# Asking earlier for the first five tiles' rows and the second and third tile's matrices, on one SyncE queue

## The chip, the cores and the metric

The kernel runs on one core of one Trainium2 chip. The metric is device microseconds of one execution. Five engines run their own instruction streams: TensorE (PE, matrix products), VectorE (DVE), ScalarE (ACT), GpSimd (POOL) and SyncE (SP), which here only issues DMAs and waits. SP's DMAs go to one queue (q1 in the profile), GpSimd's indirect DMAs to another (q0), and both are served by the same 16 DMA engines.

## The reference, cut to what matters

Sixteen images are cut into 36 patches each, embedded, and joined with 77 text rows, which gives 16 batches of 113 tokens of width 256. A Mamba2 block follows, then a mixture of eight experts in which each token goes to its two best.

```python
h = _L0_tok_ref(x, tok_W, tok_b, tok_pos_embd)            # patches @ W.T + b + pos
h = jnp.concatenate([h, txt], axis=1)                     # (16, 113, 256)
h = h + attn(layernorm(h))                                # layer norm, in-projection, scan, gate, out-projection
# h = h + ffn(layernorm(h)), ffn with E=8 experts, F=1024:
logits = einsum('bsd,ed->bse', tgt, Wr) + br
top_v, top_i = jax.lax.top_k(logits, 2);  top_w = softmax(top_v)
hid = relu(einsum('bsd,efd->bsef', tgt, W1) + b1)
o   = einsum('bsef,edf->bsed', hid, W2) + b2              # weighted by top_w, summed over the two experts
return layer_norm(tgt + tgt2, gamma, beta)
```

## The kernel before

The program has three stages. First the embedding and the projections; then **turns**, one per batch with a lead and a tail (`TURNS` is `range(-2, 22)`), in which each engine does its part of batch n-2 to n+2: scan, gate, out-projection, normed rows `hn_all`, routing; last the **tiles**, 36 of them, each 128 rows of one expert. In the turns GpSimd scatters every normed row to its place in `xg` (one region for each expert, in DRAM), so that a tile is 128 rows of `xg` in a row. The place and the expert of the first eight tiles (`EARLY`) are worked out after the first batches; VectorE writes them to `early_at` and `early_slot`, and `early_done` tells it. Their rows are there when `placed_early` has its full count.

For tile i SyncE loads: `load_first_weights(i)`, the first matrix of its expert with bias (1028 KB) into one of three buffers `w1[i % 3]`; and `load_rows(i)`, the rows `xrow` (129.5 KB in packets of 1036 B) and the expert's second bias to 128 partitions, `brow` (128 KB in packets of 1024 B), each in one of eight buffers, of which the first five lie in memory that nothing else uses. Both read the expert's number with a `value_load` from SBUF into a register of SyncE, `load_rows` also the place. The eight second matrices `w2` (1024 KB each) stay in SBUF: five are loaded in turns 1 to 5, two (`w2[2]`, `w2[1]`) in turn 15 and the last (`w2[0]`) in turn 16, since gate and scan buffers lie where they go. `keep_rows(b)`, at the end of turn b+2, stores batch b's `hn_all` and `h_all` rows to DRAM with four DMAs, 224 KB and 2 KB together.

An engine's instructions are issued in the order in which they are written, and SyncE's stand around the change as follows (before the change): turn 14 `w1[0]`, rows of tiles 0 and 1, `keep_rows(12)`; turn 15 `w2[2]`, `w2[1]`, `w1[1]`, `keep_rows(13)`; turn 16 `w2[0]`, `w1[2]`, `keep_rows(14)`; turn 17 `keep_rows(15)`; behind the turns the rows of tiles 2, 3 and 4; then for i from 3: `w1[i]` as soon as tile i-3's hidden rows are out, and the rows of tile i+2.

TensorE does the first tiles' work within the last turns: `turn_x(0)` (a transpose of the rows) in turn 15, `first_product(0)` and `turn_x(1)` in turn 16, `first_product(1)` and `turn_x(2)` in turn 17, behind them the rank products of the last batches, and in turn 18

```python
pe.wait_ge(early_done, 1)
pe.wait_ge(w2_in, 16 * EXPERTS)      # all eight second matrices
second_product(0)                    # begins with a value_load
```

and behind the turns `count`, `first_product(2)`, `turn_x(3)`, `second_product(1)`. From there the loop of tiles runs first product, transpose of the next, second product of the last. `turn_x(i)` waits for `x_in`, `first_product(i)` for `w1_in`. ScalarE and VectorE take half of each tile's hidden rows out of PSUM (L946, L1304), ScalarE scales the result (L933), VectorE adds the bias (L1311), and GpSimd adds it to `acc` in DRAM with an indirect DMA (L1627), once the stores of `keep_rows` have all landed (`kept`). `load_first_weights`, `load_rows` and `load_second_weights` issue at L394, L403 and L404, and L408.

Of the kernel before, what the change touches and what calls it, by code (L numbers as in the profile page):

```python
# [38 lines left out]
X_FIRST = 5  # L39
X_LEAD = 2  # L40
W1_RING = 3
# [33 lines left out]
def build(nc, d, out):  # L75
    with ExitStack() as ctx:
# [225 lines left out]
        def due(b):  # L302

            return 0 <= b < BATCH
# [22 lines left out]
        def _(sp):  # L327
# [33 lines left out]
            def store_decays(part):  # L361
                sp.wait_ge(dec_ev, part + 1)
                sp.dma_start(dec_dram[part * P // 2:(part + 1) * P // 2, :], dec_t[part][:, :]).then_inc(dec_out, 16)

            def load_decays(b):
                sp.wait_ge(dec_out, 16 * (b // (BATCH // 2) + 1))
                if b >= DEC_RING:
                    sp.wait_ge(scan_done, b - DEC_RING + 1)
                at = dec_dram[b * HEADS:(b + 1) * HEADS, :].rearrange("h t -> (h t)").unsqueeze(0)
                sp.dma_start(decs[b % DEC_RING][:, :], at.to_broadcast([P, HEADS * LEN])  # L370
                             ).then_inc(dec_in[b % DEC_RING], 16)

            def keep_rows(b):
                sp.wait_ge(hn_done, b + 1)
                for rows in (slice(0, SPREAD), slice(SPREAD, LEN)):
                    to = slice(b * LEN + rows.start, b * LEN + rows.stop)
                    sp.dma_start(acc[to, :], hn_all[rows, hcols(b)]).then_inc(kept, 16)
                    sp.dma_start(h_dram[to, :], h_all[rows, cols(b)]).then_inc(kept, 16)

            def slot_of(i):  # L380
                return (early_slot, i) if i < EARLY else (tile_slot, i - EARLY)

            def load_first_weights(i):
                if i < W1_RING:

                    sp.wait_ge(xs_mm, BATCH)
                    sp.wait_ge(s_mm, BATCH)
                else:
                    sp.wait_ge(h_ev_act, i - W1_RING + 1)
                    sp.wait_ge(h_ev_dve, i - W1_RING + 1)  # L390
                slots, at = slot_of(i)
                e = sp.value_load(slots[0:1, at:at + 1], min_val=0, max_val=EXPERTS - 1)
                src = d["w1"][bass.ds(e, 1), :, :].rearrange("e p n -> (e p) n")
                sp.dma_start(w1[i % W1_RING][:, :], src).then_inc(w1_in[i % W1_RING], 16)  # L394

            def load_rows(i):
                if i >= X_RING:
                    sp.wait_ge(y_out, 16 * (i - X_RING + 1))
                slots, at = slot_of(i)
                where = early_at if i < EARLY else tile_at  # L400
                e = sp.value_load(slots[0:1, at:at + 1], min_val=0, max_val=EXPERTS - 1)
                first = sp.value_load(where[0:1, at:at + 1], min_val=0, max_val=EXPERTS * REGION) * P
                sp.dma_start(xrow[i % X_RING][:, :], xg[bass.ds(first, P), :]).then_inc(x_in[i % X_RING], 16)  # L403
                sp.dma_start(brow[i % X_RING][:, :], d["b2"][bass.ds(e, 1), :].to_broadcast([P, DIM])  # L404
                             ).then_inc(b2_in[i % X_RING], 16)

            def load_second_weights(e):
                sp.dma_start(w2[:, e, :], d["w2"][e]).then_inc(w2_in, 16)  # L408

            for n in TURNS:  # L410
                if n == -2:
                    store_decays(0)
                if due(n + 2):
                    load_decays(n + 2)
                if n == 1:
                    store_decays(1)
                if 1 <= n < 1 + EXPERTS - W2_LATE:
                    sp.wait_ge(row_ev, BATCH // 2)
                    load_second_weights(EXPERTS - n)
                if n == BATCH - 2:  # L420
                    sp.wait_ge(early_done, 1)
                    load_first_weights(0)
                    sp.wait_ge(placed_early, 16 * TOP * EARLY_BATCHES)
                    load_rows(0)
                    load_rows(1)
                if n == BATCH - 1:
                    sp.wait_ge(scan_done, BATCH)
                    sp.wait_ge(xsd_done, BATCH)
                    sp.wait_ge(dtx_done, BATCH)
                    for e in range(W2_LATE - 1, 0, -1):  # L430
                        load_second_weights(e)
                    load_first_weights(1)
                if n == BATCH:
                    sp.wait_ge(y_mm, BATCH)
                    load_second_weights(0)
                    load_first_weights(2)
                if due(n - 2):
                    keep_rows(n - 2)


            for i in range(2, W1_RING + X_LEAD):
                load_rows(i)
            for i in range(W1_RING, TILES):
                if i == EARLY:
                    sp.wait_ge(table_done, 1)
# [343 lines left out]
        def _(act):  # L789
# [171 lines left out]
            for j in range(COLUMNS):  # L961
                for t, (first, _) in enumerate(TAIL):
                    if j == first:
                        act.wait_ge(tail_shift, t + 1)
                at = slice(j * DIM, (j + 1) * DIM)
                act.activation(u_end[:, at], u_end[:, at], ACT.Identity, bias=back_shift[:, j:j + 1],
                               scale=back_rstd[:, j:j + 1]).then_inc(tail_norm, 1)
# [765 lines left out]
```

## Time and profile before

| | us |
|---|---|
| median of 3 runs | 476.77 |
| lowest, highest | 469.64, 476.92 |
| the profiled execution's own time | 475.01 |
| its span, first to last instruction | 473.2 |
| TensorE busy in it | 424.8 (90%) |
| mean granted TensorE clock, as a share of full speed | 0.951 |

The span plus 1.81 us around it is the profiled execution's time. Times of instructions are counted from the span's start. The turns end and the tiles begin around 185 us; TensorE's last product ends at 440 us.

### The profile page before, as it was taken

To read this page: it belongs to the slowest core of one execution; us is meant where nothing else is said; L and a number is where in the kernel's file an instruction comes from. 1 tells how busy PE (TensorE), PEld (TensorE's weight loads), DVE (VectorE), ACT (ScalarE), POOL (GpSimd) and SP (SyncE) were. 2 spreads that over 40 slices of the span, in tenths; PEclk is the share of its full clock that TensorE was granted. 3 is DMA by queue.
4 is the path that set the end of the run, shared out by engine and by line. 5 is a ranking of instruction groups with operands and counts; after the bars stand their busy time and mean duration, and the time that the engine had idled before them with its cause. 6 is when DMAs were issued, how large, how long until landed. Compare 5 with 4: busy or idle time off the path is not lost.

```text
span 473.2 us, 9216 instructions
## 1 busy us (share of the span) xinstructions
PE 424.8 (90%) x2740; PEld 358.7 (76%) x2740; DVE 270.4 (57%) x970; ACT 176.4 (37%) x589; POOL 148.7 (31%) x119
## 2 busy tenths in 40 slices
PE   5999999999998786999999999999999999999100
PEld 4776566666676675999999999999999999999100
DVE  0685968889889973564343443456743434423086
ACT  1355977777776531122212122122122221221042
POOL 4140012355334553122212112233442221221273
PEclk9978999999999898999999999999999999999755
DMA  8901647745344899789767899767676676532344
GB/s 258 320 28 57 222 152 244 226 117 145 106 129 129 252 408 290 232 247 267 217 164 231 204 243 302 178 209 219 165 242 212 167 230 195 160 101 24 71 128 137
DMA packets 37427, 90.27 MB, mean 191 GB/s; under 512 B 5449, under 2 KB 25065, under 8 KB 31353
## 3 DMA queue, kind: packets, MB, share of 16 engines
q1 hardware_dynamic: 28644, 77.32, 50.9%
q0 software_dynamic: 6864, 10.82, 12.5%
q10 hardware_dynamic: 1872, 1.55, 1.1%
q8 instruction: 24, 0.39, 0.4%
q14 instruction: 23, 0.19, 0.1%
HBM read 73.77 MB, written 15.90 MB: 189 GB/s over the span
## 4 chain that ended last, share of the span: by engine, by line
PE 71%; DVE 11%; POOL 6%; DMA 5%; issue 3%; ACT 3%; SPq 1%; ACTq 0%; DVEq 0%; POOLq 0%
PE bank L717 26%; PE bank L703 26%; POOL xg L1605 5%; PE bank L558 3%; PE bank L541 3%; PE bank L640 2%; PE bank L485 2%; DMA xrow<-xg 2%; PE bank L521 2%; PE bank L690 2%; DMA acc<-yrow,xrow 2%; PE bank L629 1%; PE bank L533 1%; DVE gm L1124 1%; DVE stats L1511 1%
## 5 line engine op out<-in xcount | busy, mean ns | idle before, releaser
L703 PEld LDWEIGHTS bank<-xcol,w 128*128 128x128 f32 x1152 | 134.0, 192 | 2.1 <-issue 0.3
L703 PE MATMUL bank<-xcol,w 128*128 128x128 f32 x1152 | 134.7, 275 | 0.3 <-DVE rank L1222 0.2
L717 PE MATMUL bank<-w,hcol 128*128 x576 | 131.8, 383 | 0.8 <-issue 0.8
L717 PEld LDWEIGHTS bank<-w,hcol 128*128 128x128 f32 x576 | 107.9, 192 | 14.3 <-issue 0.8
L1627 POOL DMA_INDIRECT acc<-yrow,xrow x36 | 56.0, 1555 | 188.6 <-DVE yrow L1311 119.5
L1304 DVE TENSOR_SCALAR hcol<-bank,w 128x128 f32<-128x128 f32 x144 | 40.5, 344 | 81.8 <-PE bank L703 81.7
L933 ACT ACTIVATE yrow<-bank,rate 128x256 f32<-128x256 f32 x36 | 17.1, 475 | 146.3 <-PE bank L717 146.3
L946 ACT ACTIVATE hcol<-bank,w 128x128 f32<-128x128 f32 x144 | 41.1, 368 | 53.4 <-PE bank L703 47.0
L1311 DVE SCALAR_TENSOR_TENSOR yrow<-brow,rate,yrow 128x256 f32<-128x256 f32 x36 | 17.4, 484 | 54.9 <-ACT yrow L933 54.9
L1605 POOL DMA_INDIRECT xg<-hn_all,numbers x32 | 36.7, 1148 | 28.6 <-ACT hn_all L891 12.3
L640 PE MATMUL bank<-w_out,yt 128*113 128x256 f32 x128 | 32.1, 395 | 2.1 <-DVE yt L1133 2.0
L1116 DVE TENSOR_TENSOR_SCAN gm<-decs,delta 113x452 f32<-113x452 f32 x32 | 34.0, 1102 | 0.0
L1596 POOL TENSOR_TENSOR rstd<-ve,mhalf 113x1 f32<-113x1 f32 x16 | 15.8, 988 | 56.0 <-DVE ve L1152 55.9
L883 ACT ACTIVATE dtx<-xs,dt_all 113x64 f32<-113x64 f32 x128 | 32.2, 340 | 2.2 <-DVE xs L1061 2.2
L848 ACT ACTIVATE xsd<-xs,consts 113x64 f32<-113x64 f32 x128 | 32.1, 334 | 2.1 <-DVE xs L1061 2.1
L558 PE MATMUL bank<-w_in,nt_all 128*113 128x512 f32 x64 | 30.9, 605 | 0.0
L541 PE MATMUL bank<-nt_all,w_in 128*128 128x452 f32 x64 | 28.8, 573 | 0.0
L640 PEld LDWEIGHTS bank<-w_out,yt 128*113 128x113 f32 x128 | 22.0, 181 | 7.0 <-DVE yt L1133 2.3
L485 PE MATMUL bank<-patch,w_tok 128*128 128x288 f32 x48 | 15.0, 481 | 4.8 <-DMA patch<-in_patch 4.8
L558 PEld LDWEIGHTS bank<-w_in,nt_all 128*113 128x113 f32 x64 | 11.3, 178 | 9.8 <-issue 8.8
L541 PEld LDWEIGHTS bank<-nt_all,w_in 128*128 128x128 f32 x64 | 11.6, 199 | 8.6 <-issue 7.6
L1124 DVE TENSOR_TENSOR gm<-gm,scores 113x904 f32<-113x904 f32 x16 | 17.5, 1093 | 0.0
(153 smaller groups left out, 472.1 us busy)
## 6 DMA issues: line engine op xcount, KB each, us to landing
w<-in_w SPq DMA_DIRECT2D x36, 1028.0 KB, 5.2
w<-in_w SPq DMA_DIRECT2D x8, 1024.0 KB, 7.8
decs<-dec_dram SPq DMA_DIRECT2D x16, 452.0 KB, 4.3
xrow<-xg SPq DMA_DIRECT2D x36, 129.5 KB, 4.3
brow<-in_b SPq DMA_DIRECT2D x36, 128.0 KB, 4.3
h_end<-h_dram POOLq DMA_DIRECT2D x1, 1808.0 KB, 16.6
acc<-hn_all SPq DMA_DIRECT2D x16, 112.0 KB
h_dram<-h_all SPq DMA_DIRECT2D x16, 112.0 KB
```

The source lines that it names most:

```text
L541: mm = pe.matmul(dst[:, 0:GLEN], w_in[:, k, C_Z + c * P:C_Z + (c + 1) * P], nt_all[:, k, at], start=(k == 0), stop=(k == KD - 1))
L558: mm = pe.matmul(bank_x[0:LEN, :], nt_all[:, k, cols(b, LEN)], w_in[:, k, C_X:C_BC], start=(k == 0), stop=(k == KD - 1))
L640: mm = pe.matmul(bank_out[0:LEN, 0:DIM], yt[b % RING][:, k, :], w_out[:, k, :], start=(k == 0), stop=(k == KI - 1))
L703: mm = pe.matmul(dst, w1[i % W1_RING][:, at:at + P], xcol[i % RING][:, k, :], start=(k == 0), stop=(k == KD - 1))
L717: mm = pe.matmul(dst, hcol[i % RING][:, k, :], w2[:, bass.ds(e, 1), k * DIM:(k + 1) * DIM], start=(k == 0), stop=(k == KF - 1))
L848: i = act.activation(xsd[b % 3][:, cols(h, HEAD)], xs[b % RING][:, cols(h, HEAD)], ACT.Copy, scale=rows8[:, 3 * HEADS + h:3 * HEADS + h + 1])
L883: i = act.activation(dtx[b % 3][:, cols(h, HEAD)], xs[b % RING][:, cols(h, HEAD)], ACT.Copy, scale=dt_all[:, b * HEADS + h:b * HEADS + h + 1])
L946: op = act.activation(hcol[i % RING][:, f, :], hidden[i % RING][0][:, f * P:(f + 1) * P], ACT.Relu, bias=b1[:, f:f + 1])
L1116: i = dve.tensor_tensor_scan(gm[b % RING][:, at], decs[b % DEC_RING][0:LEN, at], delta[:, :], 0.0, ALU.mult, ALU.add)
L1304: op = dve.tensor_scalar(hcol[i % RING][:, f, :], hidden[i % RING][1][:, f % 4 * P:(f % 4 + 1) * P], b1[:, f:f + 1], 0.0, ALU.add, ALU.max)
L1605: pool.indirect_dma_start(xg[:, :], bass.IndirectOffsetOnAxis(place_p[:, at:at + 1], 0), hn_p[:, b * XW:(b + 1) * XW], None).then_inc(plac ...
L1627: pool.indirect_dma_start(acc, bass.IndirectOffsetOnAxis(xrow[i % X_RING][:, X_TOKEN:X_TOKEN + 1].bitcast(U32), 0), yrow[i % Y_RING][:, :] ...
```

## The change

SyncE's stream alone is changed. In turn 14 it asks for the rows of tiles 0 to 4 and then for the first matrices of tiles 1 and 2, all behind `w1[0]`; the places where tile 2 to 4's rows (behind the turns), `w1[1]` (turn 15) and `w1[2]` (turn 16) were asked for are gone. Every DMA and every value_load of before is still there, once each. What was behind them in the order of the queue, `keep_rows(12)` to `keep_rows(15)` and `w2[2]`, `w2[1]`, `w2[0]`, is now issued behind three more pairs of row loads and two more matrices, and `w1[3]` follows `keep_rows(15)` directly.

```diff
                     sp.wait_ge(early_done, 1)
                     load_first_weights(0)
                     sp.wait_ge(placed_early, 16 * TOP * EARLY_BATCHES)
-                    load_rows(0)
-                    load_rows(1)
+                    for i in range(X_FIRST):
+                        load_rows(i)
+                    load_first_weights(1)
+                    load_first_weights(2)
                 if n == BATCH - 1:
                     sp.wait_ge(scan_done, BATCH)
                     sp.wait_ge(xsd_done, BATCH)
                     sp.wait_ge(dtx_done, BATCH)
                     for e in range(W2_LATE - 1, 0, -1):
                         load_second_weights(e)
-                    load_first_weights(1)
                 if n == BATCH:
                     sp.wait_ge(y_mm, BATCH)
                     load_second_weights(0)
-                    load_first_weights(2)
                 if due(n - 2):
                     keep_rows(n - 2)
 
 
-            for i in range(2, W1_RING + X_LEAD):
-                load_rows(i)
             for i in range(W1_RING, TILES):
```

## Rows read from the trace of the kernel before

**Rows 1.** The page: TensorE's share, the chain that ended last, by engine

```profile
PE 424.8 (90%) x2740; PEld 358.7 (76%) x2740; DVE 270.4 (57%) x970; ACT 176.4 (37%) x589; POOL 148.7 (31%) x119
PE 71%; DVE 11%; POOL 6%; DMA 5%; issue 3%; ACT 3%; SPq 1%; ACTq 0%; DVEq 0%; POOLq 0%
```

**Rows 2.** Busy time by stretch: engines, granted clock, DMA share, GB/s

```profile
155.00:160.00 5.00, 3.63 (x15) 2.85 (x15) 4.90 (x16) 3.93 (x16) 2.89 (x3) 0.76 0.87 277
...
180.00:185.00 5.00, 1.03 (x10) 0.75 (x8) 1.87 (x9) 0.20 (x1) 0.27 (x1) 0.99 0.93 251
185.00:190.00 5.00, 4.95 (x16) 4.12 (x17) 0.30 (x2) 0.00 (x0) 1.92 (x2) 0.67 0.86 252
...
200.00:240.00 40.00, 40.00 (x276) 37.65 (x276) 19.83 (x85) 9.78 (x35) 9.34 (x6) 1.00 0.83 229
```

**Rows 3.** Timeline of TensorE, turn 17 to tile 2: start, duration, what, idle before

```profile
176.67 3.81 PE L703 MATMUL bank<-xcol,w 128*128 128x128 f32 x32 [0.25 <-DVE rank L1222]
...
183.75 0.44 PE L690 MATMUL bank<-ident,xrow 128*128 128x128 f32 x2 [3.27 <-DMA xrow<-xg]
...
184.05 0.24 PE L672 MATMUL bank<-seen,before 113*113 113x8 bf16 x2
...
185.05 5.32 PE L717 MATMUL bank<-w,hcol 128*128 x16 [0.75 <-issue]
...
190.26 3.82 PE L703 MATMUL bank<-xcol,w 128*128 128x128 f32 x32
```

**Rows 4.** The chain that ended last: a tile's second product at full clock

```profile
194.29 3.46 PE bank L717 x16
```

**Rows 5.** Timeline of SyncE's queue: start and duration of each issue

```profile
152.70 0.38 SPq L394 DMA_DIRECT2D w<-in_w  x1
154.43 0.36 SPq L403 DMA_DIRECT2D xrow<-xg  x1
...
156.63 0.34 SPq L403 DMA_DIRECT2D xrow<-xg  x1
...
159.98 0.84 SPq L408 DMA_DIRECT2D w<-in_w  x2
161.80 0.34 SPq L394 DMA_DIRECT2D w<-in_w  x1
...
166.68 0.36 SPq L408 DMA_DIRECT2D w<-in_w  x1
168.02 0.37 SPq L394 DMA_DIRECT2D w<-in_w  x1
...
175.56 0.38 SPq L403 DMA_DIRECT2D xrow<-xg  x1
...
178.57 0.33 SPq L403 DMA_DIRECT2D xrow<-xg  x1
...
183.30 0.33 SPq L394 DMA_DIRECT2D w<-in_w  x1
```

**Rows 6.** Issues and us to landing, stretches of w1[0]; w2[2]; w1[1]; w2[0]; w1[2]; rows of tile 2

```profile
w<-in_w SPq DMA_DIRECT2D x1, 1028.0 KB, 5.0
...
w<-in_w SPq DMA_DIRECT2D x1, 1024.0 KB, 8.0
...
w<-in_w SPq DMA_DIRECT2D x1, 1028.0 KB, 12.7
...
w<-in_w SPq DMA_DIRECT2D x1, 1024.0 KB, 11.3
...
w<-in_w SPq DMA_DIRECT2D x1, 1028.0 KB, 13.9
...
xrow<-xg SPq DMA_DIRECT2D x1, 129.5 KB, 8.1
```

**Rows 7.** DMA queues in the stretch 166 to 180 us: packets, MB, share of 16 engines

```profile
q1 hardware_dynamic: 1118, 4.65, 82.3%
q0 software_dynamic: 387, 1.05, 19.0%
```

## The prediction

> **What bounds the kernel now.** I read the page's first and fourth part first. TensorE is busy for 90% of the span, and 71% of the chain that ended last runs through it [rows 1], so a change on SyncE's queue can pay only where TensorE waits for a DMA. The stretches by busy time say where that is: in 200 to 240 us TensorE is busy for 40.00 of 40 us at full granted clock [rows 2], and so it goes on to 440 us. The tiles therefore have no wait in them to take away, and what the start of the tiles gains or loses comes through to the end one for one. In 180 to 185 us TensorE is busy for 1.03 us of 5, and in the next 5 us the granted clock is 0.67 [rows 2]. The timeline names the wait: the transpose of tile 2's rows, `turn_x(2)`, stands 3.27 us for `xrow` [rows 3]. After it come the rank products, to 184.29 us, then 0.75 us of issue ahead of `second_product(0)` (the value_load behind the `w2_in` wait), and that product takes 5.32 us from 185.05 [rows 3] where a later one takes 3.46 [rows 4]. So 1.86 us of it is price of the lower clock, 1.2 in place of 2.4 GHz for part of it, which it got behind an almost idle stretch. In all some 5 us of the start of the tiles hang on this wait. The rest of the kernel has nothing to do with the lines of the change.
>
> Why is `xrow` late? SyncE asks for tile 2's rows at 175.56 us [rows 5], behind `keep_rows(15)` in its stream, and they take 8.1 us to land, at 183.7 [rows 6]; `w1[0]`, asked for into a quiet queue, took 5.0 with eight times the bytes [rows 6]. In between the queue is full: `w2[2]` asked for at 159.98 landed 8.0 us later, `w1[1]` (161.80) 12.7 later, `w2[0]` (166.68) 11.3 later and `w1[2]` (168.02) 13.9 later [rows 5, 6], that is at 168.0, 174.5, 178.0 and 181.9. With `w2[1]` between the first two, five matrices land about 3.5 us apart, and tile 2's rows land right behind the last. What TensorE waits for is the end of a backlog, not one slow transfer.
>
> **The change part by part.** (1) Rows 2 to 4 leave their place behind the turns. With them asked for in turn 14, the 3.27 us wait goes: they need little and would land before 170. `turn_x(2)` can then start when `first_product(1)` ends, at 176.67 + 3.81 = 180.5 us [rows 3]. The transpose and the rank products took 183.75 to 184.29 [rows 3], 0.54 us, so TensorE stands before `second_product(0)` at 181.0.
>
> (2) What is late next. `second_product(0)` waits for all eight second matrices, and `w2[0]`, the last, landed at 178.0 before. The change puts it further back, so SyncE's stream must be counted. Each `load_rows` occupies the stream for two value_loads and two issues: 156.63 - 154.43 = 2.2 us in turn 14, when the DMA engines have room, and 178.57 - 175.56 = 3.0 us in the backlog [rows 5]. I take 2.2, the row from the same place. Rows 2, 3 and 4 go out at 158.8, 161.0 and 163.2. From a row load to the next matrix takes 1.7 us (three row loads at 3.0 from 175.56 end with tile 4's at 181.6, and `w1[3]` goes at 183.30 [rows 5]), so `w1[1]` goes at 164.9. A matrix behind a matrix takes 1.0 to 1.3 us (159.98 + 0.84 to 161.80, and 166.68 to 168.02 [rows 5]): `w1[2]` at 166.2. `keep_rows(12)` is four issues at about 0.4: to 168. Then `w2[2]` and `w2[1]` at 168.2 and 168.6 instead of 160.0 and 160.4. `keep_rows(13)` holds the stream to 170.5, and `w2[0]` goes at about 170.6 instead of 166.68. The waits in front of all these (scan, gate, normed rows) are over by then, so the stream never stands still.
>
> (3) When does it land? From 166 to 180 us the queue of SyncE moved 4.65 MB, 0.33 MB a us, beside 1.05 MB of GpSimd's scatter [rows 7]; the scatter of the last batches isn't moved by the change and stays beside it. From `w1[1]` to `w2[0]` the queue has five matrices of 1.05 MB and two `keep_rows` of 0.23, 5.7 MB or 17.2 us at that rate. `w1[0]` alone took 5.0 us for 1.05 MB, 1.8 more than at 0.33 MB a us; I take these 1.8 as the time before data flow. So `w2[0]` lands at 164.9 + 1.8 + 17.2 = 183.9. A second way gives the same: before, five matrices needed from 159.98 to 181.9, 21.9 us, of which the first took 8.0 where one without a store ahead of it took 5.0; 164.9 + 21.9 - 3.0 = 183.8. The backlog hardly gets shorter; it starts 5 us later, and only the order in it is different.
>
> (4) TensorE's new wait ends at 183.9; 0.75 to 1.0 us for the value_load behind it, since it can't run ahead of the wait, and `second_product(0)` starts at 184.8 us, against 185.05. The wait for `xrow` has been traded for one on `w2`. TensorE is idle for 3.8 us in one piece where it was for 3.27 and 0.75 with 0.54 of work between, so I leave the clock as it was: 5.32 us. Sum: 184.8 - 185.05 = -0.2 us.
>
> (5) What costs nothing, and its cover. `w1[1]` now lands at about 170 and is needed at 176.67; `w1[2]` at 173.5 and is needed at 190.3 [rows 3]. `keep_rows(12)` to `keep_rows(15)` go later by up to 8.6 us, the last by about 2, and land behind `w2[0]`, near 186; only the first add into `acc` waits for them, and tile 0's product ends at 190.4 [rows 3]: 4 us of cover, and GpSimd's adds have none of TensorE's time behind them until then. `w1[3]` can be asked for some 5 us earlier, and rows 5 with it, but it lands behind `w2[0]` and TensorE wants it after 197.8 (190.26, and the durations 3.82, 0.22 and 3.46 of what stands before); no gain. The number of DMAs, bytes and value_loads is the same.
>
> **One rule weighed.** The matrices in the backlog land 3.5 us apart, about 0.30 MB a us [rows 5, 6]. The Trainium skill (DMA: Bandwidth & Descriptors, section Anatomy of one DMA) puts a DMA at 2.0 us and its bytes over 436 GB/s: by it the 5.7 MB would be through 15.1 us after 164.9, at 180.0, before TensorE asks. That page would thus give the first rival below; the trace's rate speaks against it. The same page's section on queues says that each DMA engine takes the descriptors of a ring in order; the order of landing above agrees with it (rows 2 behind `w1[2]`), and no run here yet shows the two swapped.
>
> **The rivals.** *The second matrix is there in time.* If SyncE's queue got what both queues moved in 166 to 180 us, 5.70 MB in 14 us or 0.41 MB a us [rows 7], `w2[0]` would land at 164.9 + 1.8 + 14.0 = 180.7, ahead of TensorE. For it: between 155 and 160 us the engines moved only 277 GB/s [rows 2], so the row loads may slip through there almost free, and the scatter may take less. Against it: its 1.05 MB are still to be moved. Then `second_product(0)` starts at 181.0 + 0.75, or 181.8, the clock isn't lowered, it ends at 185.2 against 190.37: 5.1 us gained, 469.9 beside the profiled 475.01, or 471.6 beside the median. It decides below a landing of 181; between 181 and 184 the gain is what is left, with or without the 1.86 us.
>
> *The second matrix is later than tile 2's rows were.* One mechanism: the value_loads of rows 2 to 4 and of `w1[1]` go at the backlog's 3.0 us a pair rather than 2.2, since they now run while `w1[0]` and rows come in, and `w1[1]` goes 2.4 to 3 us later; at the rate of 0.30 instead of 0.33 the 5.7 MB take 19 us. The landing is 164.9 + 3 + 1.8 + 19 = 188.7 at the far end and 186.5 with the first alone. Every us behind 184.1 is one lost, and a wholly lowered clock makes the product 6.92 us (twice 3.46), 1.6 more. That is +2.5 to +6, 479 to 483 beside the median. For it: the value_loads did stretch once DMA was busy [rows 5]. Against it: the two pairs in turn 14 didn't, with `w1[0]` still in flight.
>
> *The wait moved isn't a wait of the usual run.* The runs before lie between 469.64 and 476.92, and the lowest is 5.4 us under the profiled one, which is about what the whole stall is worth. If most executions have a shorter stall, the change finds less to take and gives less back: within 1 us of the median.
>
> **How the numbers follow.** The profiled execution took 475.01 us, 473.2 of span and 1.8 around it, and lies 1.76 under the median of the runs. The forecast is made on its own time, -0.2 us, or 474.8, and carried to the median: 476.5. Chances: the traded wait (474.5 to 479) 0.55; in time, or most of the gain (470.5 to 474.5) 0.25; later (over 479) 0.14; the stall not usual 0.06, also near the median. The range 470.5 to 480.5 takes in the first rival's end and half of the second's. A change under 2% (9.5 us) can't be told here from none, and both bounds, 5.1 gained and 6 lost, lie inside it; what is left for the outside is what I have not seen, 0.04 faster and 0.05 slower.
>
> **What would show it.** In the trace of the changed kernel: `turn_x(2)` starts right behind `first_product(1)` with no wait for `xrow`; SyncE's row issues are 2.2 us apart, `w2[0]` issued near 170.6 and landing near 184; TensorE's largest wait in 175 to 190 us ends on a DMA of `w2`, and `second_product(0)` starts within 2 us of 185 and takes about 5.3 us. I am wrong if `w2[0]` lands before 181 or behind 187, if its landing isn't bound by the rate of the backlog, or if the later stores hold back GpSimd's first add.

## The result and the profile after

| | before | changed |
|---|---|---|
| median of 22 runs each | 471.32 us | 475.95 us |
| lowest, highest | 468.92, 476.92 | 475.01, 478.5 |
| profiled execution | 475.01 | 477.5 |

The changed kernel is slower: ratio 1.0103, 95% interval 1.0083 to 1.0123, or 4.6 us by the medians. The forecast had it 0.2 us faster. Two things have to be kept apart here. With 22 runs the median of before is 471.32 and not the 476.77 of the three shown first; and by the two profiled executions alone the change costs 2.5 us.

First TensorE's longest wait between 150 and 200 us in the changed kernel, from the list of waits (lines of the changed file stand 2 lower from L442 on: L715 is the second product):

```profile
PE bank L715 <- issue: 7.0, 1, 7.0
```

Then the chain that ended last, the same stretch (start, duration, what):

```profile
172.00 14.30 DMA w<-in_w
186.30 1.21 issue
187.51 5.56 PE bank L715 x16
...
193.11 3.68 PE bank L701 x32
```

The list puts the 7 us down to "issue"; the chain names the release, a DMA of a weight matrix that was asked for at 172.00 and landed at 186.30. That is `w2[0]`, the last second matrix. TensorE's timeline shows what stood ahead:

```profile
176.38 3.81 PE L701 MATMUL bank<-xcol,w 128*128 128x128 f32 x32 [0.41 <-DVE rank L1220]
180.02 0.38 PE L688 MATMUL bank<-ident,xrow 128*128 128x128 f32 x2
...
187.51 5.56 PE L715 MATMUL bank<-w,hcol 128*128 x16 [7.00 <-issue]
...
192.97 3.82 PE L701 MATMUL bank<-xcol,w 128*128 128x128 f32 x32
```

The transpose of tile 2's rows follows `first_product(1)` at once; the 3.27 us wait of [rows 3] is gone, as forecast. But `second_product(0)` starts at 187.51, not at 185.05 [rows 3] or the 184.8 of the forecast. By stretches (engines, then granted clock, DMA share, GB/s):

```profile
155.00:160.00 5.00, 3.66 (x13) 2.90 (x14) 4.90 (x17) 3.79 (x15) 3.00 (x3) 0.72 0.87 249
160.00:165.00 5.00, 4.47 (x38) 3.31 (x37) 4.16 (x22) 1.15 (x3) 3.28 (x5) 0.94 0.90 191
165.00:170.00 5.00, 4.55 (x43) 3.66 (x42) 3.99 (x23) 2.28 (x5) 3.44 (x5) 1.00 0.97 234
170.00:175.00 5.00, 4.70 (x42) 4.39 (x41) 3.65 (x30) 0.76 (x2) 2.97 (x4) 1.00 1.03 416
...
180.00:185.00 5.00, 0.52 (x7) 0.43 (x5) 2.08 (x10) 0.00 (x0) 1.51 (x2) 0.95 1.01 406
185.00:190.00 5.00, 2.48 (x6) 2.04 (x7) 0.00 (x0) 0.00 (x0) 0.40 (x1) 0.50 1.05 414
```

From 160 to 170 us the DMA engines are 90 to 97% busy and yet move only 191 to 234 GB/s; in the stretches shown from 170 on they move 406 to 416. The matrices start flowing late and then go at that rate to the end. In 185 to 190 the granted clock is 0.50 throughout, the lower of the two levels; in [rows 2] it was 0.67. SyncE's queue:

```profile
152.40 0.39 SPq L394 DMA_DIRECT2D w<-in_w  x1
...
161.03 0.33 SPq L403 DMA_DIRECT2D xrow<-xg  x1
...
163.22 0.33 SPq L403 DMA_DIRECT2D xrow<-xg  x1
...
164.89 1.49 SPq L394 DMA_DIRECT2D w<-in_w  x2
166.43 0.79 SPq L377 DMA_DIRECT2D acc<-hn_all  x1
167.26 1.23 SPq L378 DMA_DIRECT2D h_dram<-h_all  x1
...
169.31 0.90 SPq L408 DMA_DIRECT2D w<-in_w  x2
...
172.00 0.36 SPq L408 DMA_DIRECT2D w<-in_w  x1
...
176.36 2.33 SPq L378 DMA_DIRECT2D h_dram<-h_all  x1
179.78 0.38 SPq L394 DMA_DIRECT2D w<-in_w  x1
```

`w1[1]` goes at 164.89, where the forecast had it (164.9), and `w2[0]` at 172.00 instead of 170.6. The issues and landings of `w1[1]` and of `w2[0]`, each alone:

```profile
w<-in_w SPq DMA_DIRECT2D x1, 1028.0 KB, 7.7
...
w<-in_w SPq DMA_DIRECT2D x1, 1024.0 KB, 14.3
```

The first matrix of the backlog took 7.7 us, not 5.0.

### The profile page after: what moved, and what is told of

It is laid out like the page before. It is cut to its first block, busy times and chain, and to the rows that moved or that the text cites. A ratio compares the mean times of both kernels' runs of the same rounds, so it can differ in the third digit from the quotient of the medians.

```text
span 475.6 us, 9216 instructions
## 1 busy us (share of the span) xinstructions
PE 424.6 (89%) x2740; PEld 358.8 (75%) x2740; DVE 276.2 (58%) x970; ACT 176.2 (37%) x589; POOL 148.6 (31%) x119
## 4 chain that ended last, share of the span: by engine, by line
PE 80%; DMA 6%; DVE 5%; SPq 4%; ACT 2%; issue 2%; POOL 0%; DVEq 0%; ACTq 0%; POOLq 0%
PE bank L715 26%; PE bank L701 26%; PE bank L556 6%; PE bank L539 5%; PE bank L638 5%; DMA w<-in_w 3%; PE bank L627 2%; PE bank L483 2%; PE bank L519 2%; DMA acc<-yrow,xrow 2%; PE bank L688 2%; PE bank L531 1%; DVE h_end L1535 1%; PE bank L621 1%; DMA u_end<-acc 1%
## 5 line engine op out<-in xcount | busy, mean ns | idle before, releaser
L715 PE MATMUL bank<-w,hcol 128*128 x576 | 132.1, 383 | 7.0 <-issue 7.0
L715 PEld LDWEIGHTS bank<-w,hcol 128*128 128x128 f32 x576 | 108.0, 193 | 20.6 <-issue 7.1
L638 PE MATMUL bank<-w_out,yt 128*113 128x256 f32 x128 | 32.3, 397 | 2.1 <-DVE yt L1131 2.0
L1282 DVE SCALAR_TENSOR_TENSOR rate<-xrow,row_f,rate 128x1 f32<-128x1 f32 x28 | 21.6, 772 | 1.0
```

The source lines that it names most:

```text
L638: mm = pe.matmul(bank_out[0:LEN, 0:DIM], yt[b % RING][:, k, :], w_out[:, k, :], start=(k == 0), stop=(k == KI - 1))
L715: mm = pe.matmul(dst, hcol[i % RING][:, k, :], w2[:, bass.ds(e, 1), k * DIM:(k + 1) * DIM], start=(k == 0), stop=(k == KF - 1))
```

## The experiments

In what follows times count from the issue of `w1[0]` where they are called "behind w1[0]", since executions differ by some 3 us ahead of it: it goes at 152.70 and 152.40 in the first profiles of before and after, at 149.4 to 149.8 in most later ones, and at 152.5 and 152.7 again in w1_2_back and scatter_late. "The backlog" is the run of matrices from the first one asked for behind the early row loads up to `w2[0]`.

**Before, profiled again.**

> The kernel before, unchanged, looked at once more. Theory of the unlucky look (the profiled execution of before, 475.01 us, had a longer stall than the usual one, since the runs' median is 471.3): tile 2's rows land 2 to 4 us earlier than 183.7, the wait for them ahead of turn_x(2) is 0 to 1.5 us instead of 3.27, and the time is 470 to 472. Rival, that the stall is the same each time and the runs differ elsewhere (the tail, the start): 3.3 us again, and 470 to 477 with the difference outside 175 to 190 us.

It took 471.58 us, and the expectation was half right. Issue of `w1[0]`, wait and start of the second product:

```profile
149.46 0.38 SPq L394 DMA_DIRECT2D w<-in_w  x1
...
180.42 0.44 PE L690 MATMUL bank<-ident,xrow 128*128 128x128 f32 x2 [2.16 <-DMA xrow<-xg]
...
181.71 5.40 PE L717 MATMUL bank<-w,hcol 128*128 x16 [0.74 <-issue]
...
187.00 3.82 PE L703 MATMUL bank<-xcol,w 128*128 128x128 f32 x32
```

`second_product(0)` starts 32.25 us behind `w1[0]` (181.71 - 149.46), against 32.35 in the first profile (185.05 - 152.70 [rows 3, 5]): the stalled part takes the same time although the wait reads 2.16 in one and 3.27 in the other, because TensorE came to it 1.0 us later behind `w1[0]`. Of the 3.4 us between 475.01 and 471.58, 3.2 lie ahead of the issue of `w1[0]`. The stretch from 25 to 50 us, in the first profile and then in this one, shows a granted clock of 0.80 and of 0.93 (and 0.80 in the first profile of the changed kernel):

```profile
25.00:50.00 25.00, 24.06 (x116) 16.68 (x115) 18.12 (x72) 13.85 (x39) 6.74 (x5) 0.80 0.20 69
```

```profile
25.00:50.00 25.00, 23.18 (x116) 14.84 (x116) 20.38 (x73) 14.96 (x42) 6.69 (x5) 0.93 0.23 83
```

**The changed kernel, profiled again.**

> The changed kernel, unchanged, looked at once more. The profiled executions of before and after both carried some 3 us from ahead of turn 14 (w1[0] asked for at 152.7 and 152.4, in the second look at before at 149.4), with two stretches of lowered clock before 46 us instead of one. If that is drawn anew in each execution: w1[0] goes at 149.4 or 152.4, and from there to the start of second_product(0) it is 35 us again (before: 32.35 in both looks), w2[0] landing 14 us behind its issue; 475 to 476. Rival, that this look too was an unlucky one: below 34 us.

475.45 us; 475.4 median, ratio to before 1.0094 (1.006 to 1.0127).

```profile
149.44 0.38 SPq L394 DMA_DIRECT2D w<-in_w  x1
...
185.22 6.03 PE L715 MATMUL bank<-w,hcol 128*128 x16 [6.53 <-issue]
...
191.14 3.82 PE L701 MATMUL bank<-xcol,w 128*128 128x128 f32 x32
```

From `w1[0]` to the second product it is 35.8 us, against 35.1 in the first profile and 32.3 before. TensorE thus gets to the second product 2.8 and 3.5 us later, and with the lowered clock (6.03 and 5.56 us for the product, 5.40 and 5.32 before) `first_product(2)` starts 3.0 us later in the first pair of profiles (40.6 against 37.6 behind `w1[0]`) and 4.2 later in the second (41.7 against 37.5). From the issue of `w1[0]` to the end of the execution it is 322.3 and 322.1 us before and 325.1 and 326.0 changed, 2.8 and 3.9 more. So what stands behind the stall adds little or nothing.

**Each half alone.** The first kernel has the rows of tiles 2 to 4 in turn 14 and the matrices where they were; the second has `w1[1]` and `w1[2]` in turn 14 behind the rows of tiles 0 and 1, and the other rows behind the turns. Against before:

```diff
# rows_only, turn 14 (and no load_rows(2) to (4) behind the turns)
-                    load_rows(0)
-                    load_rows(1)
+                    for i in range(X_FIRST):
+                        load_rows(i)
# mats_only, turn 14 (and no load_first_weights(1), (2) in turns 15, 16)
                     load_rows(1)
+                    load_first_weights(1)
+                    load_first_weights(2)
```

> The rows of tiles 2 to 4 go out in turn 14, the matrices of tiles 1 and 2 stay in turns 15 and 16. Theory of the backlog (what TensorE waits for is set by the MB ahead of it in SyncE's queue): w2[0] is asked for at about 170.2 with w2[2], w2[1] and w1[1] ahead of it but not w1[2], so it lands at 183 to 184, 2.5 us earlier than the 186.3 of the changed kernel; second_product(0) starts near 184.7; time 2 to 3 us under the changed kernel and 1 to 3 over the usual before. Rival of the stream (w2[0] lands a fixed 14.3 us behind its own issue, whatever is ahead): 184.5, hardly to be told here. Rival that the rows cost nothing and the moved matrices are all of the loss: the time of before, 471.

> w1[1] and w1[2] go out in turn 14 behind the rows of tiles 0 and 1; the rows of tiles 2 to 4 stay behind the turns. SyncE reaches w1[1] at 158.6, w2[2] at 162 and w2[0] at 166.7, its own gate. Theory of the backlog: the queue starts earlier, w2[0] lands at 178 to 179 and tile 2's rows at 180 to 181, so no wait longer than 1 us is left: 469 to 471, the same as or a little under the usual before, 5 to 6 under the changed kernel. Rival that the matrices ahead of the second matrices are what costs: w2[0] lands behind 183 and the time is 474 or more.

Measured: rows_only 471.2 us, ratio 1.0015 (0.9988 to 1.0042); mats_only 471.11, ratio 1.0001 (0.9969 to 1.0034). Neither half costs or gains anything that shows, though together they cost 4.6 us. The numbers expected of rows_only were missed (4.7 us under the changed kernel where 2 to 3 were expected), and mats_only kept a wait where I expected none. In rows_only it is on `w1[1]`, asked for at 165.02 and landing 11.3 us later, ahead of `first_product(1)`; in mats_only still on tile 2's rows, which left at 172.30 and took 8.0 us:

```profile
176.46 5.44 PE L701 MATMUL bank<-xcol,w 128*128 128x128 f32 x32 [2.15 <-DMA w<-in_w]
...
182.08 3.70 PE L715 MATMUL bank<-w,hcol 128*128 x16
```

```profile
180.33 0.44 PE L690 MATMUL bank<-ident,xrow 128*128 128x128 f32 x2 [3.14 <-DMA xrow<-xg]
...
181.63 5.40 PE L717 MATMUL bank<-w,hcol 128*128 x16 [0.75 <-issue]
```

Whatever is last of what TensorE needs first carries the wait. Why only both halves together cost is to be read from the issues: in mats_only the five matrices begin 5.75 us behind `w1[0]`, since two pairs of row loads stand ahead of them. In rows_only the matrices begin at 13.6 us, but `w2[0]` is the fourth of them and not the fifth, and lands 30.4 behind `w1[0]`. The changed kernel has the late beginning (12.5 us) and all five. The beginning in mats_only, and the time to landing of `w2[0]` in rows_only, asked for at 167.43:

```profile
155.18 1.48 SPq L394 DMA_DIRECT2D w<-in_w  x2
```

```profile
w<-in_w SPq DMA_DIRECT2D x1, 1024.0 KB, 12.5
```

**One matrix more, one matrix less.** Both are the changed kernel with one edit. more_mb loads expert 7's second matrix, long in SBUF, once more between `w2[1]` and `w2[0]`. In w1_2_back `w1[2]` is asked for behind `w2[0]` again.

```diff
# more_mb, turn 15, behind w2[1]
+                    sp.wait_ge(w2_in, 16 * (EXPERTS - W2_LATE))
+                    load_second_weights(EXPERTS - 1)
# TensorE then waits for 16 * (EXPERTS + 1)
# w1_2_back, turns 14 and 16
-                    load_first_weights(2)
 ...
                     load_second_weights(0)
+                    load_first_weights(2)
```

> The changed kernel with one second matrix (tile of expert 7, long since landed) loaded once more between w2[1] and w2[0]: 1.05 MB more ahead of w2[0], and 0.4 us more of SyncE's stream. Nothing else is changed. Theory of the backlog: w2[0] lands 3 to 3.5 us later than 186.3, near 189.5, and the time is 3 to 3.5 us over the changed kernel's 475.95, 479 to 480. Rival of the stream (a fixed time behind its own issue): 0.4 us later, 476.4.

> The changed kernel with w1[2] back in turn 16 behind w2[0]; the rows of tiles 0 to 4 and w1[1] stay in turn 14. Theory of the backlog: 1.05 MB less ahead of w2[0], so it lands 3.3 to 3.5 us earlier than in the changed kernel in the same frame, and the time falls by that and by about 1 us of lowered clock: 471 to 472.5. Rival of the stream (a fixed 14.3 us behind the issue of w2[0]): it is issued 1.2 to 2 us earlier, so 473.5 to 474.5.

more_mb: 478.69 us, ratio 1.0169 (1.0127 to 1.0211), 2.7 over the changed kernel. w1_2_back: 474.11, ratio 1.0065 (1.0027 to 1.0102), 1.8 under the changed kernel. That is less than expected and, by the time alone, inside the range of the rival. But its `w2[0]` lands 2.8 to 3.5 us earlier behind `w1[0]` (31.1 against 33.9 and 34.6), as the backlog wants it; that of more_mb lands 3.1 to 3.8 later (37.7). Issue of `w2[0]`, its us to landing (stretch of that issue), and the second product, first more_mb and then w1_2_back:

```profile
169.16 0.36 SPq L408 DMA_DIRECT2D w<-in_w  x1
```

```profile
w<-in_w SPq DMA_DIRECT2D x1, 1024.0 KB, 18.0
...
188.37 5.39 PE L717 MATMUL bank<-w,hcol 128*128 x16 [10.80 <-issue]
```

```profile
170.53 0.36 SPq L408 DMA_DIRECT2D w<-in_w  x1
```

```profile
w<-in_w SPq DMA_DIRECT2D x1, 1024.0 KB, 13.0
...
185.02 5.14 PE L715 MATMUL bank<-w,hcol 128*128 x16 [4.44 <-issue]
```

`w2[0]` lands 18.0 us behind its issue with one matrix more ahead, 13.0 with one less, and 14.3 and 15.1 in the changed kernel. The rival of a fixed time behind the issue is out. What fits is the time from the first matrix of the backlog asked for to the landing of `w2[0]`:

| kernel | matrices | us |
|---|---|---|
| rows_only, to the landing of w2[0] | 4 | 16.8 (163.20 to 180.0) |
| w1_2_back | 4 | 18.8 (164.74 to 183.5) |
| rows_only, to the landing of w1[2] | 5 | 20.8 (163.20 to 184.0) |
| changed, two profiles | 5 | 21.4 and 21.9 (164.89 to 186.30; 162.14 to 184.0) |
| before, to the landing of w1[2] | 5 | 21.9 (159.98 to 181.9 [rows 5, 6]) |
| more_mb | 6 | 25.3 (161.90 to 187.2) |

From w1_2_back to more_mb a matrix costs 3.2 us, and there are 5 to 6 us besides. rows_only lies up to 2.0 us under the others with as many matrices. It has one `keep_rows` among them where w1_2_back has two, which at the queue's 0.33 MB a us is worth 0.7 us; before has one too, so the rest isn't explained.

One thing about w1_2_back stays open. In its profile `first_product(2)` starts 37.6 us behind `w1[0]`, and the end comes 322.4 us behind it, both as before; by that it should cost nothing, and its runs (471.28 to 476.97) cost 3.1 us by the ratio. No run shows where these lie.

**The order within turn 14.** The same eight loads, with the three matrices ahead of the five pairs of row loads.

```diff
                     load_first_weights(0)
+                    load_first_weights(1)
+                    load_first_weights(2)
                     sp.wait_ge(placed_early, 16 * TOP * EARLY_BATCHES)
                     for i in range(X_FIRST):
                         load_rows(i)
-                    load_first_weights(1)
-                    load_first_weights(2)
```

> The changed kernel's turn 14 in another order: w1[0], w1[1], w1[2] and then the rows of tiles 0 to 4. SyncE's stream is as long, w2[0] is asked for at the same time (some 19.5 us behind w1[0]) and as many MB are ahead of it, but the two matrices go out 12 us earlier, while the DMA engines have room. Theory of the backlog (SyncE starts it late because five pairs of value_loads stand ahead of the matrices): w2[0] lands near 30 us behind w1[0]'s issue instead of 33.9, second_product(0) has little or no wait, time 469 to 472. Rival of the stream (w2[0] lands a fixed 14.3 us behind its own issue): no gain over the changed kernel, 475 to 476.

471.51 us, ratio 0.9992 (0.9959 to 1.0024): the loss is gone, though SyncE asks for `w2[0]` as late as in the changed kernel.

```profile
169.33 0.36 SPq L408 DMA_DIRECT2D w<-in_w  x1
```

```profile
w<-in_w SPq DMA_DIRECT2D x1, 1024.0 KB, 10.9
...
181.47 3.71 PE L715 MATMUL bank<-w,hcol 128*128 x16 [2.57 <-issue]
```

It is asked for 19.7 us behind `w1[0]` (19.6 and 19.5 in the changed kernel) and lands at 180.3, 30.7 behind it, against 33.9 and 34.6. So the DMA engines had time for two more matrices while SyncE was busy with ten value_loads; in the changed kernel that time passed mostly with packets of about 1 KB. From 150 to 160 us in mats_first, and from 155 to 165 in the changed kernel, the queue of SyncE (packets, MB, share of 16 engines):

```profile
q1 hardware_dynamic: 474, 3.19, 89.6%
```

```profile
q1 hardware_dynamic: 1232, 1.74, 77.2%
```

At 1.16 times the share the first moves 1.8 times the bytes. The profiled execution of mats_first, 468.94 us, is one of the shortest of its twelve (468.48 to 474.14), so that its clock stayed up isn't shown to be the usual case; the median says that the loss is gone, not that there is a gain.

**What slows the first matrix.** Three variants of the changed kernel: GpSimd's scatters of batches 12 to 15 sent behind its turns; `keep_rows(12)` and `keep_rows(13)` issued behind `w2[0]`; and `brow` of tiles 2 to 4 loaded to 16 partitions in turn 14 and in full behind the turns (that second loading isn't in the cut below).

```diff
# scatter_late, GpSimd's turns, then a second loop over them for the rest
-                if unit_of(n) is not None:
+                if unit_of(n) is not None and n < BATCH - 1:
# stores_late, turn 16 (and not in turns 14 and 15)
                     load_second_weights(0)
+                    keep_rows(BATCH - 4)
+                    keep_rows(BATCH - 3)
# few_small, load_rows for i from 2 to 4
+                    sp.dma_start(brow[i][0:16, :], d["b2"][bass.ds(e, 1), :].to_broadcast([16, DIM]))
```

> The changed kernel, with GpSimd's scatters of batches 12 to 15 (those of turns 15 to 18) sent behind its turns instead of within them. SyncE's stream and queue are those of the changed kernel. Theory that the first matrix of the backlog and all behind it are slowed by GpSimd's queue beside them (w1[1] took 7.7 us at 164.9 and w1[0] 5.0 at 152.4, where no scatter ran): w1[1] lands 1 to 2.7 us earlier, w2[0] 2.5 to 4 us earlier, as about 1 MB of scatter leaves the stretch; time 471.5 to 473.5. Rival, that the slow start is owed to the row loads' small packets ahead in SyncE's own queue: w1[1] as late as before, w2[0] at most 1.5 us earlier, 474 to 475.5.

> The changed kernel, with keep_rows(12) and keep_rows(13) issued behind w2[0] in turn 16 instead of ahead of it. Theory of the backlog: 0.46 MB in packets of 1 KB less ahead of w2[0], at the measured 0.29 to 0.33 MB a us 1.4 to 1.6 us; they are small packets, so up to 2.5 us: w2[0] lands 1.4 to 2.5 us earlier, 473 to 474.3. Rival of the stream (a fixed time behind its own issue, which comes some 2.5 us earlier as it is then bound by the gate in turn 16): 472.5 to 473, and a landing still 14 to 15 us behind the issue. Rival that stores and loads don't hold each other up: no gain, 475.4.

> The changed kernel with the second biases (brow) of tiles 2 to 4 loaded to 16 partitions in turn 14, by the same number of instructions, and in full behind the turns. Ahead of the matrices in SyncE's queue 336 of the packets of 1 KB are gone, 0.34 MB; SyncE's stream in turn 14 is as long as it was. Theory that the row loads' small packets keep the DMA engines busy at little throughput and so the matrices start late (1232 packets and 1.74 MB took 77% of the engines from 155 to 165 us, 6.3 ns a packet of all 16 engines' time): w1[1] lands 1 to 2 us earlier behind its issue (6 instead of 7.7), w2[0] 1.5 to 2.2 us earlier, 473.5 to 474.5. Rival, that bytes alone count: 0.34 MB at 0.33 MB a us are 1 us at most, and it goes before the matrices start, so 0 to 1 us: 475 to 476. Rival that the slow first matrix has nothing to do with the rows: w1[1] takes 7 to 8 us again and w2[0] lands 34 to 34.6 us behind w1[0]'s issue, as in the two looks at the changed kernel (33.9 and 34.6).

| kernel | median us, ratio (interval) | w1[1] took | first matrix to w2[0]'s landing |
|---|---|---|---|
| scatter_late | 475.78, 1.0075 (1.005 to 1.01) | 7.4 | 21.3 |
| stores_late | 475.18, 1.0063 (1.0031 to 1.0095) | 7.3 | 20.5 |
| few_small | 475.74, 1.0104 (1.0061 to 1.0147) | 6.2 | 21.8 |

None of them takes back the loss. In the two profiles of the changed kernel `w1[1]` took 7.7 and 6.7 us. scatter_late tells nothing: while `w1[1]` was in flight three scatters went out, as in the changed kernel, and its eight moved ones went out between 171.6 and 185.6 us, all still ahead of the landing at 187.1. The landing of `w2[0]` in stores_late, from the chain that ended last:

```profile
164.78 17.47 DMA w<-in_w
182.25 1.20 issue
```

It left 4.2 to 4.3 us earlier behind `w1[0]` than in the changed kernel and took 17.5, so the landing, 32.7 us behind `w1[0]`, came 1.2 to 1.8 us earlier. That is what 0.46 MB less ahead of it is worth at the rate of the queue, about 1.4 us, and speaks once more against a fixed time behind the issue. The median moved by 0.2 to 0.8 us, inside the intervals, where at least 1.1 was expected. In few_small the first matrix was faster by 0.4 to 1.4 us, which the theory of small packets and that of bytes alone both allow, but `w2[0]` landed 34.2 us behind `w1[0]` as ever. Which of its neighbours slows the first matrix stays open; with five matrices the whole takes 20.5 to 21.9 us in all of them.

**The order in which TensorE needs them.** Against before:

```diff
                     load_first_weights(0)
+                    load_first_weights(1)
 ...
                     load_rows(0)
                     load_rows(1)
+                    load_rows(2)
 ...
                         load_second_weights(e)
-                    load_first_weights(1)
 ...
-            for i in range(2, W1_RING + X_LEAD):
+            for i in range(3, W1_RING + X_LEAD):
```

> The order in which TensorE needs them: turn 14 asks for w1[0], w1[1] and the rows of tiles 0 to 2, turn 15 for w2[2] and w2[1], turn 16 for w2[0] and then w1[2]; the rows of tiles 3 and 4 stay behind the turns. Theory of the backlog: w2[0] goes at its own gate with three matrices ahead of it of which one has long landed, lands at 172 to 175 (frame with w1[0] at 149.4), w1[2] at 177 to 179, no wait is left and no lowered clock at second_product(0): 466.5 to 469, 2 to 4 under before. Rival, that another wait takes its place (w1[2] or the rows of tile 3): 470 to 472.

466.54 us, ratio 0.9908 (0.9871 to 0.9945): faster than before by 4.2 us and than the changed kernel by 9.4.

```profile
178.55 0.38 PE L691 MATMUL bank<-ident,xrow 128*128 128x128 f32 x2
...
178.90 3.70 PE L718 MATMUL bank<-w,hcol 128*128 x16
...
182.49 3.82 PE L704 MATMUL bank<-xcol,w 128*128 128x128 f32 x32
```

```profile
180.00:185.00 5.00, 5.00 (x37) 4.60 (x36) 2.54 (x15) 0.47 (x1) 2.49 (x3) 1.00 0.90 256
185.00:190.00 5.00, 5.00 (x32) 4.59 (x32) 2.16 (x10) 0.13 (x1) 1.04 (x1) 1.00 0.93 317
```

No wait, no lowered clock, and not even the 0.75 us of value_load: the product starts right behind the work ahead of it, as in rows_only, where `w2[0]` was in time too. `w2[0]` landed at 175.5 (164.91 and 10.6), `w1[2]` at 178.3, 4 us before its use. From the issue of `w1[0]` to the end it is 317.2 us, 5.0 to 5.2 less than before: the "some 5 us" that the prediction put on the whole wait.

## Why the prediction was wrong, point by point

*The place and the trade: right.* The wait for `xrow` went, a wait for `w2[0]` took its place, the rest of the kernel stayed as it was, and the changed kernel's time (475.95) lies inside the range. It was wrong in the sign and the size of what the change does: -0.2 us by its own sum, +2.5 by the two profiles, +4.6 by the medians.

*The step that failed is (3), "when does it land".* The sum gave 19.0 us from the issue of `w1[1]` to the landing of `w2[0]` (183.9 - 164.9); it took 21.4 in the first profile and 21.9 in the second. The term that was too small is the time before data flow: "1.8 us", from `w1[0]` alone in a quiet queue. By it `w1[1]` would take 5.0 us, and it took 7.7 and 6.7. In the first profile this is the whole miss of the landing (33.9 us behind `w1[0]`'s issue against 31.2), and the rate was right: from the landing of `w1[1]` (172.6) to that of `w2[0]` (186.3) four matrices and two stores took 13.7 us, and the sum had 14.0 (183.9 - 169.9). In the second profile the landing is 3.4 us late, of which the first matrix is 1.7, the rest of the backlog, 15.2 us where 14.0 stood, is 1.2, and 0.5 is a later issue. The rows that warn of it stood before me. The five matrices of before took 21.9 us from first issue to last landing [rows 5, 6], first one included at 8.0, and I took 3.0 of it off because a store stood ahead of it. With the 21.9 left whole, 164.9 + 21.9 = 186.8, and the forecast would have been +2.7 us and slower. The reason given for taking it off fell in the changed kernel itself: no store stands between the row loads and `w1[1]` there, and it was slow all the same. What makes it slow isn't shown.

*Step (2): nearly right.* The row loads went at 2.2 to 2.4 us; `w2[0]` was issued at 172.0 and not 170.6. The first two stores of `keep_rows(12)` held SyncE for 0.79 and 1.23 us where about 0.4 stood for each, and `w2[2]` went at 169.31, not 168.2. It didn't matter much: mats_first issued `w2[0]` as late and had it 3.2 to 3.9 us earlier, and stores_late issued it 4.2 us earlier for 1.2 to 1.8, with less ahead of it as well.

*Step (4).* The value_load behind the wait took 1.21 us where 0.75 to 1.0 stood, the product 5.56 where 5.32 stood; together up to 0.7 us more. In the second profile the product took 6.03. The price of the lowered clock, 1.86 us, was taken between two views: 5.32 is from the timeline and 3.46 [rows 4] from the chain, which counts from the end of what stands ahead. In the timeline the second product at full clock takes 3.70 us in needed_first and 3.71 in mats_first, so the price was 1.6 us.

*Step (5): right.* `w1[1]` and `w1[2]` were in time, and so were the stores: GpSimd's first add, at 194.90, waited for VectorE's rows.

*The rivals.* The first, `w2[0]` in time, fell: it needed 0.41 MB a us on SyncE's queue, and behind the landing of `w1[1]` four matrices and two stores, 4.7 MB, went at 0.34 and 0.31. The Trainium skill's fit (DMA: Bandwidth & Descriptors, section Anatomy of one DMA), which gave 15.1 us for the 5.7 MB, is 6.3 short of the 21.4 measured; it is stated for one DMA issued by GpSimd, and this was SyncE's queue of matrices and stores beside a second queue. The second, later than tile 2's rows, had the right outcome (+2.5 to +6) by the wrong mechanism: it let SyncE's value_loads slow down, and the pairs stayed at 2.2 to 2.4 us (2.2 to 2.7 in the second profile); what was slow was the first matrix, and in the second profile the rate (0.31, where this rival had 0.30). The third, that the profiled stall isn't the usual one, was half right: the profiled execution of before was 3.4 us longer than the second one, nearly all of it ahead of turn 14, and the stall was the same in both. Comparing 475.01 with the lowest run's 469.64 and calling the 5.4 us "about what the whole stall is worth" set two different things side by side: the stall is worth about 5 us (needed_first), but of what one execution differs from another 3.2 us lay ahead of it in the two profiles.

*The reference.* Carrying the sum to 476.77, a median of three out of runs that spread over 8 us, put the forecast near the measured 475.95 by luck, since two errors nearly cancel: the median taken was 5.4 us too high, and the cost of the change was put 4.8 us too low. Of the 4.6 us between the medians the pairs of profiles show 3.0 and 4.2 by the start of `first_product(2)`. The rest isn't settled.

## What to carry to other kernels

When a wait on a DMA is the end of a backlog, moving its load forward moves the wait to whatever is now last: list what the waiting engine needs in its own order, and ask in that order. Time such a backlog by the measured time of as many transfers from first issue to last landing, slow first one included, and not by a rate and a quiet queue's latency. Loads with value_loads ahead of them hold up the issuing engine, here by 2.2 to 2.7 us for the two loads of a tile's rows with their two value_loads: put the large transfers, which need no more than one, in front while the DMA engines would carry them.

## What the runs showed of the hardware

Issuing isn't of constant cost: a 1 KB store to `h_dram` that took SyncE 0.25 us at 150.37 in the changed kernel held it for 2.33 us at 176.36, when the three second matrices hadn't landed, and `w1[3]` went only at 179.78. That the full queue holds SyncE is an inference from the order of the rows. A DMA share of 0.9 is no sign of bandwidth used: 1232 packets moved 1.74 MB in 10 us at a share of 77.2%, 474 moved 3.19 MB at 89.6%. In the changed kernel the engines moved 191 GB/s at a share of 0.90 (160 to 165 us) and 416 at 1.03 (170 to 175 us).

The clock: behind 2.57 us of waiting mats_first ran the product in 3.71 us, before_again behind 2.16 and 0.74 us of waiting in 5.40, and the changed kernel, which waited 7.0 and 6.5, in 5.56 and 6.03. A longer wait doesn't cost more: more_mb waited 10.80 us and took 5.39. Of 23 further runs of before, eight had a mean granted clock of 0.959, at 468.5 to 470.6 us; of the 22 of the changed kernel none was over 0.953. That the shorter wait of before sometimes escapes the lowered clock and the longer one never does fits this, and may be part of what isn't settled above, but no run shows it by itself.
